# A prologue in another order in a cross-attention and FP4 feed-forward kernel

### What is the reference?

```python
def _layernorm(x, axis=-1, eps=1e-05): ...      # (x - mean) / sqrt(var + eps)

# attention: 32 heads of 16, 512 wide, context 256 wide
q = (x @ Wq).reshape(b, n, N_HEADS, HEAD_DIM)
k, v = jnp.split(ctx @ Wkv, 2, axis=-1)
q = apply_axial_rope(q, pos_map)                # angles: pos * 10000 ** (-f / 4), sin and cos
k = apply_axial_rope(k, ctx_pos_map)
w = jax.nn.softmax(einsum('bqhd,bkhd->bhqk', q, k) * scale, axis=-1)
attn = einsum('bhqk,bkhd->bqhd', w, v) @ Wout + bout

# feed-forward: FP4 weights with a scale per group of 128
gate_up = einsum('bsh,oh->bso', x, w_gu)
y = einsum('bsi,hi->bsh', silu(gate) * up, w_down)
y / sqrt(mean(y * y) + EPS)

x = x + attention(_layernorm(x), ctx_1024, pos, pos, ...)
x = x + feed_forward(_layernorm(x), ...)
```

### What does the change do?

The statistics and normalisation of the first x go ahead of the angles on VectorE, with the low part of the first context between. ScalarE does the first context's high part and the key weights ahead of the sines, and uses the exponential once right behind them instead of right before the first exponentials. The positions are loaded by ScalarE's queue, as its first transfer; the query weights come in four transfers with a semaphore each; the scales of the gate and up weights are loaded ahead of the packed weights, not behind the first stacks. The second of GpSimd's zero fills moves behind its second half of the first query rotation.

```diff
-    Q_PARTS = [(sem.wq_loaded, tmp.wq[:, k:k + 1, :], c.wq[0][:, k:k + 1, :], c.wq[1][:, k:k + 1, :])
+    Q_PARTS = [(sem.wq_loaded[k], tmp.wq[:, k:k + 1, :], c.wq[0][:, k:k + 1, :], c.wq[1][:, k:k + 1, :])
...
             load_x(0)
-            sp.dma_start(tmp.pos[:, :, :], A_pos).then_inc(sem.pos_loaded, 16)
-            sp.dma_start(tmp.wq[:, :, :], A_wq.rearrange("(k p) n -> p k n", p=P)).then_inc(sem.wq_loaded, 16)
+            for k in range(KD):
+                sp.dma_start(tmp.wq[:, k, :], A_wq[k * P:(k + 1) * P, :]).then_inc(sem.wq_loaded[k], 16)
...
             sp.dma_start(tmp.wo[:, :, :], A_wo.rearrange("(k p) n -> p k n", p=P)).then_inc(sem.wo_loaded, 16)
+            sp.dma_start(b.gu_scale[:, :, :], A_gus).then_inc(sem.gu_scale_loaded, 16)
             load_piece(0)
...
             spread_q(0)
-            sp.dma_start(b.gu_scale[:, :, :], A_gus).then_inc(sem.gu_scale_loaded, 16)
...
             set_zeros(b.kstack[0])
-            set_zeros(b.kstack[1])
             rstd(0)
             rope_add_k(0)
...
             rstd(1)
             rope_add_q(0)
+            set_zeros(b.kstack[1])
             pool.wait_ge(sem.bout_loaded, 16)
...
+            act.dma_start(tmp.pos[:, :, :], A_pos).then_inc(sem.pos_loaded, 16)
             act.dma_start(b.ctx[0][:, :], A_ctx[0]).then_inc(sem.ctx_loaded[0], 16)
...
+            ctx_hi(0)
+            weight_high(K_PARTS)
             act.wait_ge(sem.angles, 2)
...
             act.activation(c.cos[:, :, 1, :, :], cosines, ACT.Sin).then_inc(sem.tables, 1)
-            ctx_hi(0)
-            weight_high(K_PARTS)
+
+            act.wait_ge(sem.const_set, 3)
+            act.activation(c.unused[:, :], c.ln_eps[:, :], ACT.Exp)
             x_hi(0)
...
             act.wait_ge(sem.gu_scale_copied, 1)
-
-            act.wait_ge(sem.const_set, 3)
-            act.activation(c.unused[:, :], c.ln_eps[:, :], ACT.Exp)
             exps(0, 0)
...
-            angles()
             stats(0)
             mean_variance(0)
+            ctx_lo(0)
             normalise(0)
-            ctx_lo(0)
+            angles()
             weight_low(K_PARTS, 0)
```

More of the change, by code:

```diff
@@ L1616, in program @@
         sem.pos_loaded = semaphore("pos_loaded")
-        sem.wq_loaded = semaphore("wq_loaded")
+        sem.wq_loaded = [semaphore(f"wq_loaded{i}") for i in range(4)]
         sem.wk_loaded = semaphore("wk_loaded")
```

### What did one profiled run look like?

How to read it: one execution, slowest core, us unless ns; L and a number is a source line. 1 busy time by engine, 2 the same in 40 slices (tenths; PEclk the granted TensorE clock), 3 DMA queues, 4 the chain that set the end, 5 groups by cost and what they waited for, 6 DMA issues and landing times.

```text
span 410.6 us, 6369 instructions; the slowest of 8 cores (404.1 to 410.6 us)
## 1 busy us (share of the span) xinstructions
PE 344.7 (84%) x2172; PEld 270.2 (66%) x2172; DVE 273.7 (67%) x494; ACT 254.6 (62%) x591; POOL 153.7 (37%) x149
## 2 busy tenths in 40 slices
PE   0664939969969789699696879999999999999994
PEld 0443727857847568578475657687778887888873
DVE  3857745856838658568296599778667667555663
ACT  1525764855929738669186596656565666656653
POOL 7163411302102113021021024466765668566552
PEclk9988886988989979989699799999999999999999
DMA  7867390680952916809369000000000002000002
GB/s 206 254 89 105 59 135 14 88 119 2 121 86 45 123 33 84 96 2 129 41 185 119 2 1 2 2 1 0 2 0 1 2 0 105 0 0 2 0 0 102
DMA packets 17455, 24.19 MB, mean 59 GB/s; under 512 B 6416, under 2 KB 7440, under 8 KB 17296
## 3 DMA queue, kind: packets, MB, share of 16 engines
q1 hardware_dynamic: 17008, 23.14, 34.7%
q10 hardware_dynamic: 416, 0.66, 0.6%
HBM read 9.11 MB, written 2.10 MB: 27 GB/s over the span
## 4 chain that ended last, share of the span: by engine, by line
PE 50%; DMA 18%; DVE 9%; ACT 8%; SPq 7%; issue 5%; POOL 2%; POOLq 0%; ACTq 0%; DVEq 0%
DMA kstack<-kT 15%; PE misc_c L919 8%; PE et_ps L1562 6%; SPq L188 6%; PE scores L1544 6%; PE scores L1545 5%; ACT e L387 4%; PE misc_b L1562 3%; PE av_ps L1562 3%; PE misc_a L919 3%; PE misc_a L1544 3%; PE misc_a L1545 3%; PE scores L987 2%; PE et_ps L929 2%; PE av_ps L1009 2%
## 5 line engine op out<-in xcount | busy, mean ns | idle before, releaser
L387 ACT ACTIVATE e<-scores,shift 128x128 f32<-128x128 f32 x256 | 73.5, 400 | 31.1 <-DVE shift L717 28.3
L717 DVE TENSOR_REDUCE shift<-scores 128x4 f32<-128x512 f32 x64 | 43.1, 686 | 36.3 <-PE scores L987 36.0
L1354 POOL TENSOR_TENSOR part<-part 128x512 f32<-128x512 f32 x43 | 56.4, 1312 | 18.5 <-DVE part L1473 18.5
L987 PE MATMUL scores<-kstack,qstack 96*128 96x256 f32 x128 | 32.5, 350 | 35.0 <-DMA kstack<-kT 29.4
L1473 DVE SCALAR_TENSOR_TENSOR part<-scores,gu_scale_columns,part 128x512 f32<-128x512 f32 x58 | 43.3, 749 | 26.3 <-ACT part L1412 26.0
L1412 ACT ACTIVATE part<-scores,gu_scale_columns 128x512 f32<-128x512 f32 x58 | 39.8, 688 | 27.5 <-PE scores L1545 27.5
L396 ACT ACTIVATE et<-et_ps 128x512 f32<-128x512 f32 x64 | 40.4, 635 | 23.1 <-PE av_ps L1009 22.2
L1544 PE MATMUL scores<-zT,w_gu 128*128 128x512 f32 x116 | 46.7, 403 | 2.3 <-DVE part L1473 1.9
L987 PEld LDWEIGHTS scores<-kstack,qstack 96*128 96x128 f32 x128 | 21.2, 214 | 40.2 <-DMA kstack<-kT 25.0
L262 POOL TENSOR_TENSOR qr<-qr,sine_products 128x512 f32<-128x512 f32 x8 | 10.2, 1273 | 95.2 <-DVE sine_products L695 95.2
L1545 PE MATMUL scores<-zT,w_gu 128*128 128x512 f32 x116 | 45.3, 391 | 0.0
(11 more groups left out here) (139 smaller groups left out, 698.7 us busy)
## 6 DMA issues: line engine op xcount, KB each, us to landing
kstack<-kT SPq DMA_DIRECT2D x48, 128.0 KB, 7.9
qstack<-qT SPq DMA_DIRECT2D x24, 256.0 KB, 5.9
x_all<-in_x SPq DMA_DIRECT2D x8, 256.0 KB, 8.6
out<-x_all SPq DMA_DIRECT2D x8, 256.0 KB, 2.1
dn_scale<-in_L_ffn_down_scales SPq DMA_DIRECT2D x1, 1408.0 KB, 6.1
wq_raw<-in_L_xattn_Wq SPq DMA_DIRECT2D x1, 1024.0 KB, 10.4
wo_raw<-in_L_xattn_Wout SPq DMA_DIRECT2D x1, 1024.0 KB, 14.2
ctx<-in_ctx SPq DMA_DIRECT2D x7, 128.0 KB, 8.5
```

The costliest lines, as they stand in the source:

```text
L387: last = act.activation(b.e[u % 2][:, i * P:(i + 1) * P], S[u % 2][:, i * P:(i + 1) * P], ACT.Exp, bias=b.shift[u % 2][:, i:i + 1])
L717: dve.tensor_reduce(b.shift[u % 2][:, :], S[u % 2][:, :].rearrange("p (h k) -> p h k", k=P), AX.X, ALU.max, negate=True).then_inc(sem.shif ...
L987: last = nc.tensor.matmul(S[u % 2][:, 2 * P * i:2 * P * (i + 1)], b.qstack[n % 2][:, 2 * u + i, :], b.kstack[n % 2][:, :, 2 * u + i, :], s ...
L1354: engine.tensor_tensor(x[:, :], x[:, :], b.part[kind][1][i % RING][:, :], ALU.add).then_inc(sem.up_added if kind else sem.gate_added, 1)
```

### How long did it take before?

| | |
|---|---|
| time, median of 3 runs | 411.88 us (411.74 to 412.43) |
| profiled execution | 412.39 us, span of its slowest core 410.6 us |
| spans of the eight cores | 404.1 to 410.6 us |
| granted TensorE clock of the cores, mean | 0.932 to 0.948 |
| busy share of the span, PE / DVE / ACT / POOL | 84 / 67 / 62 / 37% |
| first transfer of a stack issued, last of the first query stack issued | 23.24 us, 28.64 us |
| first scores, first exponentials | 38.00 us, 39.77 us |

### What did the forecast say?

The prediction took one serial chain to the first scores, from angles to stack transfers, as the bound. It summed 0.9 us (earlier x copy) and 0.3 us (exponentials) to 1.2 us, less small losses: 410.7 us, range 409.2 to 412.3.

### What happened to the run time?

Run time went up by 0.68%.

The changed kernel takes 414.78 us (median of 4 runs, 414.23 to 415.93), the kernel before in the same series 411.81 us. The ratio is 1.0068, 95% interval 1.0045 to 1.009: slower by 2.8 us (0.0068 x 411.8).

What follows compares the result with a forecast made beforehand.

Steps and rivals of the forecast that it cites:

- The shorter angles: VectorE's angles in the prologue, no longer held up by GpSimd's zero fills, take about 2.3 us instead of 4.5 us.
- The normalised x near 8.4 us and the end of the angles near 10.7 us: On VectorE, statistics start near 6.2 us after one shorter fill, normalised x is there near 8.4, angles end near 10.7.
- The copy of the transposed x near 13.6 us, 0.9 us earlier: ScalarE's copy of x, after four sines of 0.3 us and a 1.28 us table load, starts 0.9 us earlier.
- The scores wait for stacks of unchanged bytes: Query weights, rotation and stack transfers follow the x copy rigidly, all bytes still passing; first scores at 37.1 instead of 38.00 us.
- the small losses that the forecast feared from the moved zero fill: The second fill, behind the query rotation, holds VectorE during its value weights and low query part; small losses, no size given.
- 0.3 us back at the first exponentials: The first exponentials no longer wait behind the table load after the first scores, which gives back another 0.3 us.
- the scale load to land beside the stacks either way: The scale load lands beside the stack transfers before and after the change, and is worth nothing more.
- Carried to the end: The serial chain carries the summed 1.2 us gain from the prologue to the end of the kernel, with small losses.
- The forecast's own case for a loss: Fill did not stretch the angles: they end near 12.9 us, x copy 1.2 us late, 412.8 us; slower had chance 0.13.

### Why was the prediction wrong?

The forecast was 410.7 us with a chance of 0.62 of faster; measured were 414.8 us, 2.8 us slower than before. Times without a core named are means over the eight cores.

**The main cause.** The change put ScalarE's sines behind the high part of the key weights, and put the transfer of the positions ahead of those weights in ScalarE's queue. The key weights were then ready at 8.7 to 12.1 us, 10.6 us on the mean core. Behind them stood 1.15 us of copying, a table load for the sine (1.28 us), the four sines (1.3 us) and a table load for the exponential (1.28 us), so that ScalarE's copy of the transposed x, which the first query projection needs, came 5.22 us after the weights were ready, at 15.8 us instead of 14.5. Meanwhile TensorE, which had done the key projection, stood idle for 2.8 to 4.0 us, and its query projection took 5.25 us instead of 3.26. With the sines put back ahead of the weights alone, the kernel took 1.0011 times the time of before instead of 1.0068; with the positions' and query weights' transfers put back alone, 0.9991; with the positions' transfer put back alone, 1.0015. So nearly all of the loss needed both, the new order and the late weights. The longer query projection is a matter of TensorE's clock, which was still low when it began: it rose to full at 24.6 us on the mean core instead of 18.3.

**The shorter angles: right.** The step was that VectorE's first four operations on the angles were held up by GpSimd's two zero fills. Before the change these operations began at 4.20 to 6.47 us on the eight cores and ended at 9.14 to 9.16 us on every one, and the fills ended at 9.07 us. After the change the one early fill ended at 5.6 us, before they began, and they took 0.41 us. The timeline of core 6 of the kernel before:

```profile
2.11 6.96 POOL L266 MEMSET kstack<- 96x4096 uint32 x2
4.20 4.95 DVE L596 TENSOR_SCALAR ang<-pos 128x16 f32<-128x16 f32 x4 [4.20 <-DMA pos<-in_fside_BxSx]
```

The Trainium skill, SBUF — State Buffer, section "SBUF: two separate sides", says that VectorE, in its two-port modes, and GpSimd share one pair of ports as an exclusive lock, held by whichever starts first for its whole instruction. By that rule VectorE has to wait for a fill that runs, and the traces agree. They also show that VectorE did not get in between the two fills, 3.51 us each: on seven cores it began before the first of them ended at 5.6 us, and it still waited for the end of the second.

**The normalised x near 8.4 us and the end of the angles near 10.7 us: right.** They came at 8.40 and 10.58 us, and at 7.3 and 9.4 us on the slowest core. On other cores the first context landed later, and its low part, now listed ahead of the normalisation, held both up: there the angles began at up to 10.19 us. The positions, now first in ScalarE's queue, had this effect too: TensorE took up the first context at 6.41 us instead of 4.65, and at 4.54 us with the positions' transfer put back.

**The copy of the transposed x near 13.6 us, 0.9 us earlier: this step failed.** It counted four sines and the table load of the exponential behind the angles, and left out what the change had put ahead of the sines. (Its own terms, 10.7 + 1.2 + 1.28 us, add up to 13.2 us; the 0.4 us to 13.6 us has no term.) First, the key weights: before the change they were issued at 1.17 us and landed 7.2 us later on the slowest core, and ScalarE reached them at 12.54 us, so their landing cost nothing and the trace showed no wait for them; listed ahead of the sines, they came onto the path. Second, the table load of the sine: before the change the first activation of all was a sine, and its load ran at 1.66 us in idle time. Now the first activation is a copy, ahead of which a table is loaded at 2.15 us, and the sine's load has to follow the weights.

```profile
21.10:26.60 5.50, 5.50 (x14) 1.00 0.00 0
36.81:41.55 4.74, 4.74 (x12) 0.60 1.07 128
18.30:21.32 3.02, 3.02 (x14) 1.00 0.71 167
```

The columns are stretch, its length, TensorE's busy time and instructions, granted clock, share of transfers, GB/s. The transfers are silent beside the long projection and busy beside the short one, so they are not what makes it long. The first rise is at 17.6 us on core 3 of the kernel before, ahead of the projection, and at 26.9 us on the same core after the change, behind its end. On core 1 of the kernel before it is at 20.1 us, 1.8 us into a projection of 3.83 us. On all eight cores of all eight kernels the length comes out to within 0.1 us from these records: 0.46 us a matmul (5.49 us over 12) ahead of the first rise and where the record shows the low clock, 0.25 us (3.0 us over 12) where it shows the full one. That the clock ahead of the first rise was the low one is worked out from this pace, not recorded.

The low clock lasted longer because TensorE had idled, and this is tested. Holding the key projection back until it stood side by side with the query projection, with nothing else moved earlier, gave 3.56 us instead of 5.25; the clock rose at 21.2 us and not at 24.6, 1.4 us into the projection and not 5.0. The Trainium skill, TensorE: Matmul & The Clock Gate, section "What's actually happening", says that the array runs at half its clock when it has been idle and at full clock when it has been busy. The traces agree, with 0.46 and 0.25 us a matmul.

**The scores wait for stacks of unchanged bytes: right.** From the first stack transfer to the first scores it is 15.0 us before and after (22.66 to 37.67 us, 26.00 to 41.03 us). So the small losses that the forecast feared from the moved zero fill do not show up to there.

**0.3 us back at the first exponentials, because their table load no longer stands behind the scores: right,** it was 0.41 us. But the forecast took the scale load to land beside the stacks either way and to be worth nothing, and that missed. Before the change it was the scales that ScalarE waited for ahead of that table load, here on the slowest core:

```profile
38.07 0.28 ACT L463 ACTIVATE gu_scale_columns<-gu_scale 128x88 f32<-128x88 f16 x1 [4.31 <-DMA gu_scale<-in_L_ffn_gate_up_scales]
```

After it they landed near 20 us on the same core (issued at 8.87 us, 11.5 us to landing), long before the stacks. With the exponential put back late and the scales left early, the table load ran at 34.42 us on one core, hidden ahead of scores at 39.39 us: the same gain without delaying the copy of x.

**Carried to the end: right.** Over the seven kernels measured the difference in time followed that of the first exponentials to within 0.7 us.

**The forecast's own case for a loss,** angles of unchanged length, a copy of x at 15.7 us and 412.8 us, did not happen: the angles did get shorter. That the copy came at 15.8 us all the same is a coincidence, and the time went 2 us beyond that case, about as much as the query projection stretched. A gain of about the size forecast, 1.2 us, was there with another order: with the sines ahead of the key weights and both loads as before, the kernel took 410.90 us, 0.9963 times the time of before (0.9948 to 0.9977).

### What carries over to other kernels?

When a stream is reordered, look at what each moved entry waits for, also where the old trace shows no wait. A transfer that landed four microseconds before its use shows no wait there, and its landing time has to be read from its issue and its time to landing. Count each table load at its new place, for the first activation of a stream decides which loads fall into idle time. And bringing one TensorE group forward while the next stays late opens a gap that can cost more than it gains: with the key projection 4.2 us later, side by side with the query projection, the first exponentials came 1.1 us earlier than with one projection early and one after 3 to 4 us of idleness.

### What did the runs show of the hardware?

- TensorE's pace after idling: the same twelve matmuls took 3.0 to 3.8 us where the key projection ended 0.5 to 0.9 us before (3.0 to 4.4 us with no gap, but more idleness before the key projection), and 4.3 to 5.5 us after 1.2 to 4 us of idleness. A matmul took 0.46 us before the clock's first rise and 0.25 us at full clock.
- The clock can also fall again in such a gap. With both loads put back, on one core it had risen at 13.9 us and fell at 17.3 us, 1.4 us into the query projection, which 2.6 us without a matmul had preceded; that projection took 4.31 us at a granted clock of 0.66.
- A granted clock of 1.00 in a window ahead of a trace's first clock record is no reading: the matmuls there ran at 0.46 us each, as they did where a record shows half the clock.
- One transfer of 512 KB, issued at 1.2 us on all eight cores of one chip, was ready between 6.7 and 10.2 us. The order in a queue of only three transfers, one of them of 8 KB, moved the mean by 2.5 us (10.58 against 8.11 us). Whether this comes from being issued 0.5 us later, behind the first query weights of the other queue, or from the queue itself was not tried.
- A fill by GpSimd holds some of VectorE's operations until its end: 4.95 us for four operations of 0.1 us each, and 3.26 us for one of 0.53 us. Two fills in a row held them until the end of the second.
- A table load on ScalarE took 1.28 us in every kernel, and where its input was there the activation behind it began within 0.02 us of its end.
